# Down projection by seven block products over pairs of quads, with a ring of result blocks

### What does this kernel compute?

```python
# attention part, per sequence
lam = sigmoid(u @ Wl.T + bl);  Bu = u @ Wb.T
h_t = lam_t * h_{t-1} + Bu_t                      # scan over 4096 steps
x = layernorm(u + (H @ Wc.T + u * Dp))
# feed-forward part; weights are integers of -127 to 127, SCALE = 1/127
gate = x @ (w_gate * SCALE).T                     # 1024 -> 3072
up   = x @ (w_up * SCALE).T
y    = (silu(gate) * up) @ (w_down * SCALE).T     # 3072 -> 1024
out  = layernorm(x + y)
```

### Which lines change?

For the first 22 of the 24 quads the down projection takes two quads as one product of 2x2 blocks (halves of rows by halves of columns, the inner dimension being the hidden units of one quad's two tiles), with seven block products in place of eight; both quads of a group accumulate in one PSUM tile. The tiles of a group stand in the two quads after it (16 and 12 of them), so nothing of down stands in quads 0 and 1. VectorE forms four sums of the hidden blocks, GpSimd four of the weights. The last two quads keep eight products. The accumulators become a ring of nine blocks of 128 rows, loaded and stored singly. To make room the buffers move: the states lose one of two copies, rows get a second set, and in the first part the four state output blocks stand together after the first projection of a group. In quads 0 and 1 the last rows and transposes move to later slots. The first loads and casts are in pieces of 512 columns.

```diff
+DOWN = ((1, 2, True, (1, 0)), (2, 4, True, (0, 1)), (3, 5, False, (1, 1)), (6, 1, False, (1, 1)),
+        (4, 3, False, (0, 1)), (5, 0, True, (1, 0)), (0, 6, False, (0, 0)))
-DN = (0, 0, 1, 1, 2, 1, 1, 2, 1, 1, 2, 1, 1, 2)
+DN = ((0, 0, 1, 1, 2, 1, 1, 2, 1, 1, 2, 1, 1, 2), (1, 2, 1, 1, 2, 1, 1, 2, 1, 0, 0, 0, 0, 0))
+DL = (0, 0, 0, 0, 0, 0, 0, 0, 0, 3, 3, 3, 3, 4)
...
 # TensorE, first part, own steps
                 proj(g, 0)
                 if t:
-                    y_block(t - 1, 0)
-                    y_block(t - 1, 1)
-                proj(g, 1)
-                if t:
-                    y_block(t - 1, 2)
-                    y_block(t - 1, 3)
-                proj(g, 2)
-                proj(g, 3)
+                    for b in range(4):
+                        y_block(t - 1, b, 2 + b % 2)
+                for c in range(1, 4):
+                    proj(g, c)
...
 # TensorE, a tile of down
+            def down(g, i):
+                b, k = divmod(i, 7)
+                op, wb, first, _ = DOWN[k]
...
+                elif 28 * g + i >= 2:
+                    e.wait_ge(dve_e, 28 * g + i - 1)
+                m = 0
+                for n in (2 * g, 2 * g + 1):
+                    for ht in (h_hi, h_lo):
+                        ins = e.matmul(bank(6 + i % 2), ht[n % 3][:, op * 512 + b * P:op * 512 + (b + 1) * P],
+                                       wd_o[n % 4][:, wb * 512:(wb + 1) * 512],
+                                       start=(first and m == 0), stop=(m == 3),
+                                       skip_group_check=True)
+                        m += 1
...
+                    if n == 0 and s in (5, 7, 9, 11):
+                        y_block(3, (s - 5) // 2, 3)
+                    if n == 1 and s in (4, 5, 6, 7):
+                        tr(3, s - 4, 3)
+                    if n >= 2:
+                        for _ in range(DN[n % 2][s]):
+                            down(di // 28, di % 28)
+                            di += 1
...
 # ScalarE: seven casts of hidden blocks a quad, where there were four
+                src = (sg[0], sg[2], su[0], su[2], sg[3], sg[1], su[1])[op]
+                e.copy(out=h_hi[n % 3][:, c], in_=src).then_inc(act_h, 1)
...
 # VectorE: four sums a quad (and seven remainders, where there were four)
+                e.tensor_tensor(out=su[0], in0=sg[3], in1=sg[0], op=OP.add).then_inc(dve_s, 1)
+                e.tensor_tensor(out=sg[3], in0=sg[2], in1=sg[3], op=OP.subtract).then_inc(dve_s, 1)
+                e.tensor_tensor(out=su[2], in0=su[0], in1=sg[2], op=OP.subtract).then_inc(dve_s, 1)
+                e.tensor_tensor(out=su[1], in0=sg[1], in1=su[2], op=OP.subtract).then_inc(dve_s, 1)
...
 # VectorE, order in a step of the first part
                 if t:
-                    row(t - 1, 0)
+                    for b in range(4):
+                        row(t - 1, b)
...
 # GpSimd: four sums of down weights a quad
+                e.tensor_tensor(out=w[4], in0=w[3], in1=w[2], op=OP.subtract).then_inc(pool_d, 1)
...
 # transfers of the accumulators
-            e.dma_start(out=acc[0].rearrange("p (b d) -> p b d", d=D),
-                        in_=x1_s[0:8, :, :].rearrange("b p d -> p b d")).then_inc(ld_a[0], 16)
+            def load_acc(m, i):
+                blk = dram_block(i)
+                e.wait_ge(st_x[blk % 4], 16 * (2 * m + blk // 4 + 1))
+                e.dma_start(out=acc[acc_of(m, i)], in_=x1_s[8 * m + blk, :, :]).then_inc(ld_a[i], 16)
...
+            for i in range(8):
+                store_out(0, i, i + 1)
+                if i:
+                    e.wait_ge(st_o[acc_of(0, i - 1)], 16)
+                    load_acc(1, i)
```

More of the change, by code:

```diff
@@ L62, in at @@
         return nc.alloc_sbuf_tensor_at(name, [P, cols], dt, offset=base + off).ap()
-    X0, R1, R2, R3 = 0, 57344, 57344 + 40960, 57344 + 40960 + 45056
-    SM = R3 + 67584
+    X0, GU = 0, 57344
+    H0 = GU + 28672
+    WD = H0 + 43008
+    AC = WD + 28672
+    WK = AC + 36864
+    SM = WK + 14336
     x_hi = at("x_hi", X0, 4 * 3584, F16)
     x_lo = at("x_lo", X0 + 28672, 4 * 3584, BF16)
+    wg_o = [at(f"wg_o{k}", GU + 14336 * k, 3584, F16) for k in range(2)]
+    wu_o = [at(f"wu_o{k}", GU + 14336 * k + 7168, 3584, F16) for k in range(2)]
@@ L70, in build_nc @@
+    wd_o = [at(f"wd_o{k}", WD + 7168 * k, 3584, F16) for k in range(4)]
+    h_hi = [at(f"h_hi{k}", H0 + 14336 * k, 3584, F16) for k in range(3)]
+    h_lo = [at(f"h_lo{k}", H0 + 14336 * k + 7168, 3584, BF16) for k in range(3)]
+    acc = [at(f"acc{k}", AC + 4096 * k, 1024, F32) for k in range(9)]
+    sg = [at(f"sg{k}", WK + 2048 * k, 512, F32) for k in range(4)]
+    su = [at(f"su{k}", WK + 8192 + 2048 * k, 512, F32) for k in range(3)]
     wlb_f = at("wlb_f", X0, 4096, F32)
     wc_f = at("wc_f", X0 + 16384, 2048, F32)
-    wg_o = [at(f"wg_o{k}", R1 + 14336 * k, 3584, F16) for k in range(2)]
@@ L74, in build_nc @@
[L74 to L102, removed]
@@ L103, in build_nc @@
-    sx_hi = at("sx_hi", R3 + 53248, 3584, F16)
-    sx_lo = at("sx_lo", R3 + 60416, 3584, BF16)
+    ut = [at(f"ut{k}", GU + 4096 * k, 1024, F32) for k in range(4)]
+    wlb_hi = at("wlb_hi", GU + 16384, 4096, BF16)
+    u_hi = [at(f"u_hi{k}", GU + 24576 + 16384 * k, 4096, BF16) for k in range(2)]
+    u_lo = [at(f"u_lo{k}", GU + 32768 + 16384 * k, 4096, BF16) for k in range(2)]
+    sx_hi = at("sx_hi", H0 + 28672, 3584, F16)
+    sx_lo = at("sx_lo", H0 + 35840, 3584, BF16)
+    wlb_lo = at("wlb_lo", WD, 4096, BF16)
@@ new lines, in build_nc @@
+    dp1 = at("dp1", WD + 8192, 1024, F32)
+    s_hi = at("s_hi", WD + 12288, 1024, BF16)
+    s_lo = at("s_lo", WD + 14336, 1024, BF16)
+    rows_w = [at(f"rows{k}", WD + 16384 + 4096 * k, 1024, F32) for k in range(3)]
+    rows_w.append(at("rows3", AC + 8192, 1024, F32))
+    rows_x = [at(f"rowx{k}", X0 + 43008 + 4096 * k, 1024, F32) for k in range(3)]
+    rows_x.append(at("rowx3", X0 + 24576, 1024, F32))
+    rows = [rows_w, rows_x, rows_w, rows_w]
+    wc_hi = at("wc_hi", AC, 2048, BF16)
+    wc_lo = at("wc_lo", AC + 4096, 2048, BF16)
@@ L106, in build_nc @@
+    b1 = [at(f"b1_{k}", AC + 12288 + 8192 * k, 1024, F32) for k in range(2)]
+    b2 = [at(f"b2_{k}", AC + 16384 + 8192 * k, 1024, F32) for k in range(2)]
+    tt = at("tt", AC + 28672, 2048, F32)
+    lam = [at("lam0", WK, 512, F32), at("lam1", WK + 10240, 512, F32)]
+    st_ = [[at("st0_0", WK + 2048, 512, F32), at("st0_1", WK + 6144, 512, F32)],
+           [at("st1_0", WK + 8192, 512, F32), at("st1_1", WK + 12288, 512, F32)]]
     id32 = at("id32", SM, 128, F32)
@@ L132, in build_nc @@
         ld_u = [sem(f"ld_u{k}") for k in range(4)]
+        ld_f = [sem(f"ld_f{k}") for k in range(8)]
         ld_wc, ld_dp, ld_bl = sem("ld_wc"), sem("ld_dp"), sem("ld_bl")
         ld_r = [sem(f"ld_r{k}") for k in range(4)]
+        ld_rx = [sem(f"ld_rx{k}") for k in range(4)]
         st_x = [sem(f"st_x{k}") for k in range(4)]
@@ L148, in build_nc @@
         ld_up = [sem(f"ld_up{k}") for k in range(2)]
-        ld_d = [sem(f"ld_d{k}") for k in range(3)]
-        pool_s = sem("pool_s")
+        ld_d = [sem(f"ld_d{k}") for k in range(4)]
+        pool_s, pool_d = sem("pool_s"), sem("pool_d")
         pe_gu, pe_dn = sem("pe_gu"), sem("pe_dn")
         act_s, dve_c, act_g, dve_m = sem("act_s"), sem("dve_c"), sem("act_g"), sem("dve_m")
-        act_h, dve_l, dve_e = sem("act_h"), sem("dve_l"), sem("dve_e")
-        ld_a = [sem(f"ld_a{k}") for k in range(2)]
+        act_h, dve_l, dve_e, dve_s = sem("act_h"), sem("dve_l"), sem("dve_e"), sem("dve_s")
+        ld_a = [sem(f"ld_a{k}") for k in range(8)]
         ld_x = [sem(f"ld_x{k}") for k in range(7)]
@@ L157, in build_nc @@
             sem("dve_st2"), sem("act_sd2"), sem("dve_nm2"), sem("act_o"))
-        st_o = sem("st_o")
+        st_o = [sem(f"st_o{k}") for k in range(9)]
         block = E(nc.Block())
@@ L220, in y_block @@
                     e.wait_ge(dve_sl, 2 * t + 2)
-                if b < 2:
+                if t == 3:
+                    if b == 0:
+                        e.wait_ge(act_b, 12)
+                    else:
+                        e.wait_ge(dve_r, 12 + b)
+                elif b < 2:
                     if t:
@@ L281, in _ @@
                         tr(t - 1, h, 2 + h % 2)
-            def down(n, i, bk):
-                half, b = divmod(i // 2, 4)
-                dh = i % 2
+            def down(g, i):
+                b, k = divmod(i, 7)
+                op, wb, first, _ = DOWN[k]
                 if i == 0:
-                    e.wait_ge(ld_d[n % 3], 16 * (n // 3 + 1))
-                    e.wait_ge(act_h, 4 * n + 3)
-                    e.wait_ge(dve_l, 4 * n + 3)
+                    e.wait_ge(pool_d, 8 * (g + 1))
+                if b == 0:
+                    e.wait_ge(act_h, made(2 * g + 1) + op + 1)
+                    e.wait_ge(dve_l, made(2 * g + 1) + op + 1)
+                if g == 0 and i < 2:
+                    e.wait_ge(act_b, 16)
+                elif 28 * g + i >= 2:
```

(300 more changed lines are left out.)

389 lines of the change are left out of this document (197 added, 192 removed).

### What did one profiled run look like?

The page is one execution under the profiler, slowest core; times in us unless marked ns, Lnnn a source line. Parts: engine busy times, 40 slices in busy tenths (PEclk is TensorE's granted clock), DMA queues, the critical chain, the costliest instruction groups (busy, mean ns, idle before and its releaser), DMA issues.

```text
span 1261.3 us, 16514 instructions; the slowest of 8 cores (1248.1 to 1261.3 us)
## 1 busy us (share of the span) xinstructions
PE 1152.7 (91%) x5312; PEld 528.8 (42%) x5312; DVE 666.2 (53%) x971; ACT 346.7 (27%) x508; POOL 332.6 (26%) x303
## 2 busy tenths in 40 slices
PE   6999895784679999999999999999999999999993
PEld 2444443341334444444444444444444444444441
DVE  3512484854454555544555544666445555445567
ACT  3422445153421222221222221243212222212224
POOL 0026262433113311233311233303333212333000
PEclk9999997987779999999999999999999999999997
DMA  8543423145756221022221175223222210222003
GB/s 257 140 131 122 134 68 134 34 173 153 215 154 173 51 51 33 19 51 51 51 51 28 24 217 118 51 49 136 51 51 50 51 33 19 51 51 51 1 1 133
DMA packets 34179, 107.50 MB, mean 85 GB/s; under 512 B 3120, under 2 KB 10288, under 8 KB 33968
## 3 DMA queue, kind: packets, MB, share of 16 engines
q1 hardware_dynamic: 23728, 68.69, 16.4%
q0 software_dynamic: 10368, 37.75, 16.2%
HBM read 120.06 MB, written 24.12 MB: 114 GB/s over the span
## 4 chain that ended last, share of the span: by engine, by line
PE 80%; DVE 8%; issue 4%; ACT 4%; DMA 3%; DVEq 0%; POOL 0%; SPq 0%; ACTq 0%; POOLq 0%
PE pp L352 43%; PE pp L298 25%; PE pp L197 10%; DMA xl_s<-sx_lo 2%; DVE rows L601 1%; DVE stat L605 1%; ACT rows L415 1%; DVE stat L744 1%; PE pp L232 1%; PE pp L243 1%; DVE acc L739 1%; DMA wlb_f<-wlb 1%; DVE st L587 1%; DVE x_lo L644 1%; DVE sx_lo L644 1%
## 5 line engine op out<-in xcount | busy, mean ns | idle before, releaser
L739 DVE SCALAR_TENSOR_TENSOR acc<-pp,acc 128x512 f32<-128x512 f32 x384 | 259.5, 688 | 213.7 <-PE pp L298 196.8
L298 PE MATMUL pp<-wd_o,h_hi 128*128 128x512 f16 x768 | 292.0, 380 | 21.4 <-DVE acc L739 19.4
L298 PE MATMUL pp<-wd_o,h_lo 128*128 128x512 f16 x768 | 292.1, 380 | 0.0
L352 PE MATMUL pp<-x_hi,wg_o 128*128 128x512 f16 x672 | 256.4, 382 | 15.1 <-DVE rows L601 12.9
L352 PE MATMUL pp<-x_lo,wg_o 128*128 128x512 bf16 x672 | 256.4, 382 | 0.0
L352 PE MATMUL pp<-x_hi,wu_o 128*128 128x512 f16 x672 | 255.9, 381 | 0.0
L352 PE MATMUL pp<-x_lo,wu_o 128*128 128x512 bf16 x672 | 255.5, 380 | 0.0
L856 POOL DMA_DIRECT2D wg_o<-wg x24 | 13.8, 574 | 448.9 <-PE pp L352 448.9
L298 PEld LDWEIGHTS pp<-wd_o,h_hi 128*128 128x128 f16 x768 | 75.3, 98 | 116.3 <-issue 27.2
L298 PEld LDWEIGHTS pp<-wd_o,h_lo 128*128 128x128 bf16 x768 | 75.2, 98 | 89.8 <-issue 0.6
L197 PE MATMUL pp<-u_hi,wlb_hi 128*128 128x512 bf16 x256 | 98.2, 384 | 14.0 <-ACT wlb_hi L442 11.3
(11 more groups left out here) (87 smaller groups left out, 1060.3 us busy)
## 6 DMA issues: line engine op xcount, KB each, us to landing
ut<-u_t SPq DMA_DIRECT2D x32, 512.0 KB, 5.0
wg_o<-wg POOLq DMA_DIRECT2D x24, 512.0 KB, 5.2
wu_o<-wu POOLq DMA_DIRECT2D x24, 512.0 KB, 7.6
wd_o<-wd POOLq DMA_DIRECT2D x24, 512.0 KB, 8.9
rows<-u_r SPq DMA_DIRECT2D x16, 512.0 KB, 7.2
x_s<-rows SPq DMA_DIRECT2D x16, 512.0 KB, 3.1
acc<-x_s SPq DMA_DIRECT2D x2, 4096.0 KB, 23.8
out<-acc SPq DMA_DIRECT2D x16, 512.0 KB, 6.3
```

What stands on the lines that cost most here:

```text
L298: ins = e.matmul(bank(bk), ht[n % 2][:, s], wd_o[n % 3][:, w], start=(k == 0), stop=(k == 3))
L352: ins = e.matmul(two(bank(bk)), wt[:, w], xmov(lo, xi, dc), start=(i == 0 and k in (0, 1, 3)), stop=(i == 7 and k in (3, 5, 6)), skip_grou ...
L739: e.scalar_tensor_tensor(out=acc[m][:, c], in0=bank(bk), scalar=OF, in1=acc[m][:, c], op0=OP.mult, op1=OP.add).then_inc(dve_e, 1)
```

### What were the times without the change?

| | before |
|---|---|
| time, median of 3 (lowest to highest) | 1264.89 us (1262.96 to 1269.27) |
| the profiled execution's own time | 1262.82 us |
| its span, slowest core (of 1248.1 to 1261.3 us) | 1261.3 us |
| TensorE matmul busy (instructions) | 1152.7 us, 91% (5312) |
| VectorE busy | 666.2 us, 53% (971) |
| ScalarE busy | 346.7 us, 27% (508) |
| GpSimd busy | 332.6 us, 26% (303) |

### What happened to the run time?

Run time went down by 3.5%.

The changed kernel takes 0.9647 of the time before, with a 95% interval of 0.9588 to 0.9706: about 1219 us against 1264.03 us. The ratio is the result; differences on one core are used only to find where the time went.

The account below looks back on a forecast made before the run. TensorE was taken to bound the kernel: 1264.9 - 38 (matmuls) + 3 (small waits) - 30 (seam) - 3 (clock) - 2 (opening loads) = about 1195 us, range 1174 to 1222.

Parts of the forecast that it names:

- the sum: Whole kernel: 1264.9 - 38 + 3 - 30 - 3 - 2 = about 1195 us.
- The main cause: Down projection, 22 of 24 quads: 8 matmuls less a quad, 176 in all at 0.216 us, 38 us gained.
- VectorE's extra work is hidden: In the quads: 3.4 us more VectorE work on about 20.7 a quad, mostly fitting between TensorE's tiles.
- 3 us allowed for small waits: Between the tiles of the quads: 3 us added for small waits beside the extra VectorE, ScalarE and GpSimd work.
- the 30 us "of the 50 as gained": Seam of the two stages, 240 to 400 us: of TensorE's 50 us idle, 30 are gained.
- the smaller first loads, put at 2 us: Opening of the kernel: loads in smaller pieces give about 2 us.
- what would remain: At the seam: stores of the split state, and VectorE with rows and sums in the first quad, remain.
- The clock term of 3 us: At the seam, where the granted clock is 0.66 to 0.86: 3 us more gained from the clock.
- The closing stays: End of the kernel: no gain or loss counted.

Follow-up runs that it names:

- the last kernel: Changed kernel with GpSimd's seam arithmetic left out and quad 0's result rows ahead of sums and remainders: 0.9463 (0.9435 to 0.9490), 1196.34 and 1196.98 us.

### Why was the prediction right, and where its sum was not?

The forecast was 1195 us in a range of 1174 to 1222 us; the kernel takes about 1219 us (0.9647 of 1264.03, interval 0.9588 to 0.9706). It is faster, as was said, and mainly for the reason given; but 45 us were gained where the sum had 70. That the range held is in part luck: the matmuls left out give 1221 us by themselves, just inside its end.

- **The main cause held.** 176 matmuls less at 0.216 us were put at 38 us. The kernel before with 176 of its down matmuls and 44 additions simply left out took 0.9663 (0.9642 to 0.9684), 42.6 us less. That is the whole of the measured gain; all else in the change nets to about 2 us, within the intervals. Where the 4.6 us beyond the 38 come from was not traced.
- **VectorE's extra work is hidden, as was said.** Five operations more a quad, net, were not to lie on the path, with 3 us allowed for small waits. From 500 to 800 us TensorE is busy for 299.19 us, VectorE for 201.83 instead of 159.76.
- **The failed step is the 30 us "of the 50 as gained" at the seam of the two stages.** From 240 to 400 us TensorE idled 50 us (41.5 on core 2), and 30 of them were taken as gained, since down starts two quads later, accumulators come in single blocks and rows get VectorE's time first. On core 2 of each kernel some 5 us came. Ahead of quad 0 TensorE's waits at the transposes fell from 26.9 to 16.9 us (the smaller first loads, put at 2 us, gave about 4 us besides, and quad 0 begins at 241.9 instead of 256.2 us). But from the start of quad 0 to 400 us its waits went from 32.4 to 37.6 us. Of the old waits the one of 11 to 12 us for the accumulators is gone from its place, and one of 9.7 us stands at the new first down tiles; the last state output blocks wait 17.5 us for result rows.
- **What stands there now has two parts.** GpSimd's products of rows and sums of weights run beside VectorE's sums and remainders in quads 0 and 2 and stretch them (0.69 to 2.65 and 2.83 us), and the result rows stand behind these in VectorE's queue. With GpSimd's arithmetic there left out the kernel took 0.9565 (0.9504 to 0.9625), which overlaps the changed kernel's interval; with the rows moved ahead alone core 2 went from 1206.1 to 1200.1 us; with both it took 0.9463 (0.9435 to 0.9490), clear of it, and the waits on result rows fell from 17.5 to 6.5 us on core 2. The prediction priced VectorE's work by its length alone and did not ask who runs beside it, though it named the rows and sums of the first quad as what would remain. That the last kernel's 1196.7 us is near the forecast's 1195 proves nothing of the 30 us, since it leaves GpSimd's arithmetic out.
- **The clock term of 3 us does not show.** From the start of quad 0 to 400 us the granted clock was 0.87 and is 0.89 on core 2, with 32.4 and 37.6 us of waits in it; behind the wait of 9.7 us the next matmuls of the tile start about 0.42 us apart, where they start 0.216 apart at full clock. TensorE's busy time over the whole run fell by 35.5 us (1149.8 to 1114.3), no more than the matmuls alone account for.
- **The closing stays, nearly.** From the last gate matmul to the end it was 41.2 us and is 46.1, but 16 more matmuls stand in it, and TensorE's idle time there went from 22.3 to 23.4 us.

Not tried: the three or four tiles in each of the last slots by themselves, the first part's new order by itself, a second pair of PSUM banks for the last state output blocks, and the remainders without their wait for the stores.

### What carries over to other kernels?

When a change removes waits at the seam of two stages, ask what becomes the last to arrive in the same place; here new waits of 37.6 us stood where 32.4 had been. Price an operation of VectorE whose two inputs both lie in SBUF by what GpSimd does at that moment, and put what another engine waits for ahead of it in the queue. To learn what the main term is worth, leave its work out of the old kernel: it costs one run and shows at once what all the rest nets to.

### What did the runs show of the hardware?

VectorE and GpSimd lengthen each other when both read two tensors in SBUF. In the changed kernel VectorE's 128x512 sum took 2.65 to 2.83 us beside GpSimd's 128x1024 float32 products and 0.69 us without; GpSimd's four products took 12.20 us there and 9.27 us at 167 us in the same trace. Beside GpSimd's 128x512 16-bit sums, with the rows moved ahead, VectorE's sum took 1.64 us. VectorE's operations with one input in PSUM kept their length beside GpSimd: none of the changed kernel's accumulations on core 2 took over 0.693 us (0.694 before), while GpSimd's busy time there rose from 334.9 to 455.3 us, and the result row at 267 us, beside GpSimd's sums, took 1.21 us. The Trainium skill states this in "SBUF — State Buffer", section "Who interferes with whom": a VectorE instruction with two SBUF inputs contends with a GpSimd instruction that reads SBUF, one with at most one SBUF input, outside the two-port modes, does not; these rows agree.
